# A two-layer graph kernel: when left rows are gathered, which loads go first, and who weighs the rows of the last stage

**Trace summary.** The page is one execution under the profiler, slowest core; times in us unless marked ns, Lnnn a source line. Parts: engine busy times, 40 slices in busy tenths (PEclk is TensorE's granted clock), DMA queues, the critical chain, the costliest instruction groups (busy, mean ns, idle before and its releaser), DMA issues.

```text
span 1255.2 us, 25203 instructions
## 1 busy us (share of the span) xinstructions
PE 860.5 (69%) x4120; PEld 582.2 (46%) x4120; DVE 938.3 (75%) x5837; ACT 759.1 (60%) x1249; POOL 748.7 (60%) x819
## 2 busy tenths in 40 slices
PE   3756777777877777768776777776235666677776
PEld 2533444444444444444444444444125566666665
DVE  6766778888888787878887878876334555599998
ACT  4768877888888787878787778873121111133331
POOL 4533445545454545454666566667777777777775
PEclk9777877878787778777778787876557767699998
DMA  7979999999999999999999999962222323333332
GB/s 237 328 249 365 419 394 391 364 387 365 372 378 361 357 369 358 372 379 364 377 370 376 360 370 383 384 256 48 54 51 59 65 64 65 63 71 71 70 72 58
DMA packets 68669, 329.39 MB, mean 262 GB/s; under 512 B 14994, under 2 KB 39956, under 8 KB 52244
## 3 DMA queue, kind: packets, MB, share of 16 engines
q1 hardware_dynamic: 48148, 285.69, 58.2%
q0 software_dynamic: 20480, 43.29, 15.0%
HBM read 316.08 MB, written 12.85 MB: 262 GB/s over the span
## 4 chain that ended last, share of the span: by engine, by line
POOL 31%; DMA 23%; issue 17%; DVE 16%; PE 10%; DVEq 2%; ACT 1%; POOLq 0%; SPq 0%; ACTq 0%
DMA G<-rows,gather_at 19%; POOL room L794 19%; POOL G L794 9%; PE bank L1018 4%; POOL rs L817 2%; DVE top L1181 2%; DMA rows<-stage 2%; DVE collect L1237 2%; DVE at L1184 1%; DMA room<-rows,edge_node 1%; PE bank L1073 1%; PE bank L1065 1%; PE bank L1108 1%; POOL invs L826 1%; PE bank L1101 1%
## 5 line engine op out<-in xcount | busy, mean ns | idle before, releaser
L910 ACT ACTIVATE summed_half<-room 128x4096 uint8<-128x4096 int32 x128 | 461.8, 3608 | 6.8 <-DVE edge_mid L1226 3.9
L794 POOL DMA_INDIRECT G<-rows,gather_at x320 | 310.0, 969 | 157.2 <-issue 84.7
L794 POOL DMA_INDIRECT room<-rows,edge_node x320 | 309.9, 968 | 94.1 <-issue 90.6
L1018 PE MATMUL bank<-room,planes 128*128 128x512 fp8e5 x1024 | 336.8, 485 | 0.0
L1018 PEld LDWEIGHTS bank<-room,planes 128*128 128x128 fp8e5 x1024 | 121.5, 119 | 196.4 <-issue 140.0
L1237 DVE TENSOR_SCALAR collect<-lane,edge_row,weight 128x128 f32<-128x128 f32 x640 | 177.1, 350 | 2.6 <-ACT weight L974 0.4
L892 ACT ACTIVATE away<-edge_mid,neg_mid 128x320 f32<-128x320 f32 x256 | 129.4, 553 | 81.7 <-DVE neg_mid L1332 74.5
L1101 PE MATMUL bank<-H,spread 128*128 (+1 forms) x640 | 108.4, 328 | 99.8 <-DVE spread L1230 99.8
L826 POOL TENSOR_TENSOR invs<-n2s,minus_half 128x2 f32<-128x2 f32 x64 | 52.4, 818 | 172.0 <-DVE n2s L1371 171.9
L974 ACT ACTIVATE weight<-logit 128x5 f32<-128x5 f32 x64 | 13.3, 208 | 230.3 <-DVE logit L1463 230.3
L1061 PE MATMUL bank<-count,tri 128*128 (+1 forms) x128 | 33.5, 332 | 169.5 <-DVE count L1310 169.5
(11 more groups left out here) (154 smaller groups left out, 1315.3 us busy)
## 6 DMA issues: line engine op xcount, KB each, us to landing
room<-in_adj SPq DMA_DIRECT2D x128, 2048.0 KB
G<-rows,gather_at POOLq DMA_INDIRECT x320
room<-rows,edge_node POOLq DMA_INDIRECT x320, 2.7
rows<-stage SPq DMA_DIRECT2D x16, 264.0 KB, 4.1
rows<-stage SPq DMA_DIRECT2D x64, 66.0 KB
out_rows<-hp SPq DMA_DIRECT2D x64, 64.0 KB
w0x<-in_w SPq DMA_DIRECT2D x1, 64.0 KB, 1.9
room<-in_wq SPq DMA_DIRECT2D x1, 64.0 KB, 2.1
```

The lines of the kernel that those rows point to most:

```text
L794: nc.gpsimd.indirect_dma_start(out=rows, out_offset=None, in_=table, in_offset=bass.IndirectOffsetOnAxis(ap=nodes, axis=0)).then_inc(lande ...
L910: nc.scalar.activation(summed_half[:], wide[:, par, h * HALF:(h + 1) * HALF], ACT.Copy, accum_out=entries[:, t, h:h + 1]).then_inc(halves_ ...
L1018: last = nc.tensor.matmul(words[par], planes[:, k], low_byte[:, par, k * WORDS:(k + 1) * WORDS], start=(k == 0), stop=(k == BITS - 1))
```

**Starting point.**

| | us |
|---|---|
| median of three runs | 1260.32 |
| the profiled execution | 1256.95 |
| its span | 1255.2 |
| front stage until the first tile of the steady stream | about 0 to 85 |
| GpSimd busy, of the span | 748.7 (60%) |
| VectorE busy, of the span | 938.3 (75%) |
| TensorE busy, of the span | 860.5 (69%) |
| one indirect gather, GpSimd | 0.96 |

**Computes.**

```python
h = relu(layernorm(x))
x = x + gat(h, adj, W, a)      # layer 0
h = relu(layernorm(x))
x = x + cosine(h, adj, Wq, Wk) # layer 1

def gat(x, adj, W, a):
    h = x @ W
    e = leaky(h @ a[:D] + (h @ a[D:]).T)
    att = softmax(where(adj > 0, e, -1e12), axis=1)
    return elu(att @ h)

def cosine(f, adj, Wq, Wk):
    raw = normalize(f @ Wk.T) @ normalize(f @ Wq.T).T
    p = softmax(where(adj > 0, raw, -9e15), axis=1) @ f
    p = has_edge * p + (1 - has_edge) * f
    return 0.5 * p + 0.5 * f
```

**Change tried.** Left rows of 30 tiles (60 gathers) are gathered in the stream, spread over its last 22 steps. Then 21 gathers go into the drain's steps and 7 behind them (14 tiles), and 20 tiles' gathers remain for the last stage. To make room, `h0` and `stage` of the front move into `room`, and `spread` shares the memory of `away`, so that ScalarE's next measurement waits for TensorE's reading of the marks. The first four adjacency halves are issued straight behind the loads of x and not between the stores of the front; the first halves are worked from group 4 on, not 8. In the last stage VectorE makes the one-hot of all five chunks in one unweighted operation, and ScalarE multiplies the gathered rows by their weights (five operations into `GW`).

```diff
-EARLY = 20
-AHEAD = 20
+EARLY = 30
+AHEAD = 14
+IN_DRAIN = (1, 1, 1, 1, 3, 4, 5, 5)
...
-        h0 = sb("h0", [P, 2, GROUP, D])
-        stage = sb("stage", [P, 2, GROUP, ROW])
+        h0 = room[:, 15 * D:(15 + 2 * GROUP) * D].rearrange("p (a k d) -> p a k d", a=2, k=GROUP)
+        stage = room[:, 23 * D:23 * D + 2 * GROUP * ROW].rearrange("p (a k r) -> p a k r", a=2, k=GROUP)
+        row_out = sb("row_out", [P, 2, ROW])
...
-        spread = sb("spread", [P, 2, EDGES])
+        spread = away
...
 SP
+            for t in range(2):
+                for h in range(2):
+                    load_half(t, t, h)
             for g in range(GROUPS):
                 store_h(g, g % 2)
-                if g % 2:
-                    load_half(g // 4, g // 4 % 2, g // 2 % 2)
+                if g > FREE and g % 2 and g < FREE + 8:
+                    load_half(g // 4 - FREE // 4 + 2, g // 4 % 2 ^ FREE // 4 % 2, g // 2 % 2)
...
 GpSimd
-            first = T - EARLY
+            first = 42
...
-            def step_early(s, ph):
-                step(s, (ph + first) % 2)
-                gather_left(s - first, ph)
+            done = 0
             for s in range(first, T):
-                step_early(s, (s - first) % 4)
+                step(s, s % 2)
+                upto = LEFT * EARLY * (s - first + 1) // (T - first)
+                gather_left(done, upto)
+                done = upto
...
-            done = EARLY
             for s in range(T, T + LAGS):
                 step(s, s % 2)
-                upto = EARLY + AHEAD * (s - T + 1) // LAGS
-                for t in range(done, upto):
-                    gather_left(t, t % 4)
-                done = upto
+                gather_left(done, done + IN_DRAIN[s - T])
+                done = done + IN_DRAIN[s - T]
+            gather_left(done, LEFT * (EARLY + AHEAD))
...
 ScalarE
-            FREE = 8
+        FREE = 4
...
-                    after(act, spread_ready, s - 4 + 1)
+                    after(act, spread_out, s - 4 + 1)
                     measure(s - 2, par, away_ready)
...
 ScalarE, last stage
-                        after(act, b_spread, s - 2 + 1)
+                        after(act, b_u, s - 2 + 1)
                         measure(s, par, b_away)
                     if due(s, 2):
                         after(act, b_dot, s - 2 + 1)
                         nc.scalar.activation(weight[:, par], logit[:, par], ACT.Exp).then_inc(b_weight, 1)
+                        after(act, b_weight, s - 2 + 1)
+                        after(act, b_sum, s - 4 + 1)
+                        for c in range(CHUNKS):
+                            last = nc.scalar.activation(GW[:, par, c, 0:D + 2],
+                                                        edges_of(s - 2, (ph - 2) % DEEP, c)[:, 0:D + 2], ACT.Copy,
+                                                        scale=weight[:, par, c:c + 1])
+                        last.then_inc(b_scaled, 1)
...
 TensorE, last stage
                         after(pe, b_collect, s - 3 + 1)
+                        after(pe, b_scaled, s - 3 + 1)
                         after(pe, b_out, s - 5 + 1)
                         for c in range(CHUNKS):
                             last = nc.tensor.matmul(agg[odd], collect[:, odd, c],
-                                                    edges_of(s - 3, (ph - 3) % DEEP, c)[:, 0:D + 2],
+                                                    GW[:, odd, c, 0:D + 2],
                                                     start=(c == 0), stop=(c == CHUNKS - 1))
...
 VectorE, last stage
-                        after(dve, b_weight, s - 3 + 1)
-                        weigh(s - 3, odd, range(CHUNKS), b_collect)
+                        after(dve, b_sum, s - 5 + 1)
+                        nc.vector.tensor_tensor(
+                            collect[:, odd], lane[:].unsqueeze(1).broadcast_to([P, CHUNKS, P]),
+                            edge_row[:, s - 3, :].unsqueeze(2).broadcast_to([P, CHUNKS, P]), ALU.is_equal) \
+                            .then_inc(b_collect, 1)
```

More of the change, by code:

```diff
@@ L201, in build @@
         flag = sb("flag", [P, 1], I32)
-        unread = h0[:].rearrange("p a k d -> p (a k) d")
+        unread = sb("unread", [P, 2, D])
         n2s = sb("n2s", [P, 2, 2])
@@ L206, in build @@
         kn_t = away[:, 0, 2 * D:3 * D]
-        qn_b = spread[:, 0, 0:CB]
+        qn_b = room[:, 0:CB]
         p_b = collect[:, 0, 0:4].rearrange("p c q -> p (c q)")
@@ L309, in build @@
         b_collect = sem("b_collect")
+        b_scaled = sem("b_scaled")
         b_sum = sem("b_sum")
@@ L365, in general_sync @@
         def general_sync(sp):
+            for k in range(4):
+                sp.wait_ge(l_gathered[k], 16 * LEFT * (EARLY + AHEAD) // 4)
             sp.wait_ge(g_dTc, 1)
@@ L671, in build @@
                    for c in range(CHUNKS)] for p in range(2)]
+        GW = room[:, T * LEFT * ROW + 12 * ROW:T * LEFT * ROW + 12 * ROW + 2 * CHUNKS * ROW] \
+            .rearrange("p (a c r) -> p a c r", a=2, c=CHUNKS)
+        product = room[:, T * LEFT * ROW + 24 * ROW:T * LEFT * ROW + 24 * ROW + CHUNKS * D] \
+            .rearrange("p (c d) -> p c d", c=CHUNKS)
         GR = room[:, T * LEFT * ROW:(T * LEFT + DEEP * (CHUNKS - LEFT)) * ROW] \
@@ L717, in step @@
                     after(sp, row_staged, s - 8 + 1)
-                    sp.dma_start(table1t[s - 8], stage[:, par, 0]).then_inc(stored1[par], 16)
+                    sp.dma_start(table1t[s - 8], row_out[:, par]).then_inc(stored1[par], 16)
             step(0, 0)
@@ L750, in _ @@
             nc.gpsimd.memset(stage[:], 1.0).then_inc(consts, 1)
-            pool.wait_ge(consts, 4)
+            nc.gpsimd.memset(row_out[:], 1.0).then_inc(consts, 1)
+            pool.wait_ge(consts, 5)
             nc.gpsimd.affine_select(out=ident[:], in_=ident[:], compare_op=ALU.not_equal, fill=1.0,
@@ L796, in gather, with gather_left @@
                     in_offset=bass.IndirectOffsetOnAxis(ap=nodes, axis=0)).then_inc(landed, 16)
-            def gather_left(t, ph):
-                after(pool, l_gathered[ph], (t - ph) * (16 * LEFT // 4))
-                for c in range(LEFT):
+            def gather_left(first, last):
+                for k in range(first, last):
+                    t, c, ph = k // LEFT, k % LEFT, k // LEFT % 4
+                    if c == 0:
+                        after(pool, l_gathered[ph], (t - ph) * (16 * LEFT // 4))
                     gather(GL[:, t, c], rows1[0:N // SIDES + 1, :], edge_node[:, t, c:c + 1], l_gathered[ph])
@@ L864, in _ @@
                     if s + EARLY + AHEAD < T:
-                        gather_left(s + EARLY + AHEAD, s % 4)
+                        gather_left(LEFT * (s + EARLY + AHEAD), LEFT * (s + EARLY + AHEAD + 1))
         @block.scalar
@@ L900, in _ @@
             norm_relu(1, 1)
-            act.wait_ge(consts, 5)
+            act.wait_ge(consts, 6)
             both(2, 0)
             both(3, 1)
-            pairs(act, 4, FREE, both)
             def add_half(t, par, h):
@@ L914, in _ @@
                 both(g, g % 2)
-                if g % 2:
-                    add_half(g // 4 - FREE // 4, g // 4 % 2, g // 2 % 2)
+                if g % 2 and g < FREE + 8:
+                    add_half(g // 4 - FREE // 4, g // 4 % 2 ^ FREE // 4 % 2, g // 2 % 2)
             stage_h(GROUPS - 2, 0)
@@ L930, in step @@
                     after(act, stored1[par], (s - 8 - par) * 8)
-                    nc.scalar.activation(stage[:, par, 0, 0:D], X[:, s - 8, :], ACT.Relu,
+                    nc.scalar.activation(row_out[:, par, 0:D], X[:, s - 8, :], ACT.Relu,
                                          bias=nm1[:, par:par + 1], scale=rs1[:, par:par + 1]) \
@@ L979, in _ @@
             pe.wait_ge(w_loaded, 80)
-            pe.wait_ge(consts, 5)
+            pe.wait_ge(consts, 6)
             nc.tensor.transpose(bank[4][:, 0:D], w0x[:, 0:D], ident[:])
@@ L1026, in _ @@
             both(3, 1)
-            pairs(pe, 4, FREE, both)
             pe.wait_ge(planes_ready, 1)
@@ L1030, in _ @@
                 both(g, g % 2)
-                if g % 2:
-                    spread_bits(g // 4 - FREE // 4, g // 4 % 2, g // 2 % 2)
+                if g % 2 and g < FREE + 8:
+                    spread_bits(g // 4 - FREE // 4, g // 4 % 2 ^ FREE // 4 % 2, g // 2 % 2)
             project(GROUPS - 1, (GROUPS - 1) % 2)
@@ L1056, in step @@
                     after(pe, u_ready, s - 10 + 1)
-                    nc.tensor.transpose(turned[par], stage[:, par, 0, 0:D], ident[:]).then_inc(f_turned, 1)
+                    nc.tensor.transpose(turned[par], row_out[:, par, 0:D], ident[:]).then_inc(f_turned, 1)
                 if due(s, 2):
@@ L1132, in keep_sources @@
                     .then_inc(sources_kept, 1)
-            dve.wait_ge(consts, 5)
+            dve.wait_ge(consts, 6)
             for k in range(BITS):
@@ L1402, in step @@
                     chain.need(half_at)
```

(11 more changed lines are left out.)

**After the run.** Change in run time: +0.54%.

The changed kernel took 1265.01 us (median of seven runs, 1263.74 to 1268.26); the kernel before, timed with it, 1257.61 us (median of seven runs). The ratio is 1.0054, 95% interval 1.0035 to 1.0073: slower by half a per cent. The spans of the two profiles, 1263.3 and 1255.2 us, differ by 8.1 us.

The account below looks back on a forecast made before the run. The prediction took GpSimd's gathers, at 1.26 us each, to set the time behind the stream. It summed 1260.3 - 25 + 4 + 3 + 0.5 to about 1242 us, 8 times in 10 between 1229 and 1256.

Parts of the forecast that it names:

- The early loads meet the same two buffers and a front that the engines pace, so the stream starts when it did: 0 us.: Front: the engines pace it, so issuing the first adjacency loads early leaves the stream's start unchanged, 0 us.
- Moving 20 gathers into the stream costs 4 us there.: Stream: three left gathers per step instead of two fit, but stand between two waits and share busy queues, plus 4 us.
- Behind the stream GpSimd sets the time, and 20 fewer gathers at 1.26 us bring 25 us, less 3 us of waits in the drain and 0.5 us in the tail.: Drain, last stage and tail: 20 fewer gathers save 25 us; waits for VectorE add 3 us, the tail half a us.
- The lighter VectorE in the last stage brings nothing, since three gathers of GpSimd take 3.8 us per tile.: Last stage: VectorE sheds about 1 us of some 3.5 us per tile, but GpSimd keeps the pace, so no gain.
- The strongest way to slower, 1268 us,: Stream: a longer norms-gathers-rows chain and ScalarE scaling delaying the gather ring eat the 25 us, 1268 us; slower had chance 0.09.

**Why the prediction was wrong.**

The main cause of the measured loss is the front. With the first adjacency loads issued straight behind x, 8 MB were in flight when the front's first stores of rows were issued; ScalarE waited 16.96 us for such a store to free its buffer, and the stream began at 99.61 us instead of 84.97. With only the front put back (loads between the stores, halves worked from group 8 on) the kernel took 1248.72 us, against 1265.01 us for the whole change: 16.3 us, more than the whole loss of 7.4 us, and the ratio to the kernel before went from 1.0054 to 0.9929. Of the 16.3 us, 13.0 lie ahead of the stream, which then began at 86.61 us.

- *"The early loads meet the same two buffers and a front that the engines pace, so the stream starts when it did: 0 us."* This step failed, and it decided the sign. The front is paced by its engines only while stores land in time: there are two buffers for the staged rows, a group takes some 3.7 us, and a store must land within about two groups; the first one took 22.5 us. In the trace before, stores already took 5.4 us in the median from 18 to 46 us with the halves coming one by one, and ScalarE had waited 2.27 us for one. I looked at what the loads wait for, not at who waits behind them. The term was 0 and measured 14.6 us. (The 1.6 us that stayed with the front put back are not explained; the staged rows still lay in other memory than before.)
- *Moving 20 gathers into the stream costs 4 us there.* It measured 11.0 us. That the gathers stand between two waits of the chain was rightly said, but the price was too low. The estimate took idle time of GpSimd, 2.6 us a step, as room for a third gather. That idle time is a wait for VectorE's norms, and the left gathers stood behind this wait, ahead of a result that VectorE needs in the same step: in the loop, not in the gap. VectorE's wait for that result rose from 1.5 to 21.8 us. With the left gathers issued ahead of the wait (front put back as well) the kernel took 1233.47 us instead of 1248.72, and the late part of the stream 268.1 us instead of 285.7. That the rows would share the busy DMA queues, the other half of the reason I gave, was not what cost: the same rows were moved in both.
- *Behind the stream GpSimd sets the time, and 20 fewer gathers at 1.26 us bring 25 us, less 3 us of waits in the drain and 0.5 us in the tail.* The path and the total held: from the last half to the end the kernel before took 409.1 us and the changed one 389.1 us, 20.0 us less where 21.5 were forecast. Two terms were off and nearly cancelled, which is luck: behind the last half there were 19 fewer layer-1 gathers, which brought 21.6 us, and one more of `G`; and GpSimd's waits for VectorE in the drain hardly changed, 7.4 us before and 7.8 after, where 3 us more were forecast.
- *The lighter VectorE in the last stage brings nothing, since three gathers of GpSimd take 3.8 us per tile.* This held: with the old last stage the kernel took 1246.53 us and with the new one 1248.72 us (front put back in both), and both profiles span 1247.0 us.
- *The strongest way to slower, 1268 us,* named the loop of norms, gathers and rows in the stream, at over a us in each of 22 steps, and scaling on ScalarE. The first half was near the truth for 11 us, half a us a step (the loop closes through the small power, not through the landed rows); the second cost nothing that can be told from zero. The front was not on the list at all, so that 1268 us lies near the measured 1265.01 by luck: with the front put back, the loop and the scaling together left the kernel at 1248.72 us.

The sum by what was measured: +14.6 in the front, +2.4 in the stream's middle, +11.0 in its late part, -20.0 behind it, together +8.1 us of span before rounding. The 2.4 us in the middle are not explained, but are no more than this stretch varies: it differed from before by -1.6, +1.1 and +2.6 us in the three kernels with the front put back, and by -1.5 us in the one with the loads on a second queue. (The terms of the forecast add up to 1242.8 us; the 1242 is rounded down.)

**What to carry to other kernels.**

In this kernel loads issued earlier were not free, because small stores had to get through behind them: look for the stores whose landing frees a buffer, and compare bytes in flight with the time that the buffer ring allows. Idle time of GpSimd was room for more gathers only on the near side of the wait that makes it; put the extra work ahead of the wait, and ahead of it in program order must not stand what another engine needs in the same step.

**What the runs showed of the hardware.**

In the changed kernel, with four halves of 2 MB ahead of them in the same queue, the first two stores of 264 KB took 22.5 and 19.7 us from issue to landing, and no row of theirs moved between 20 and 38 us. In the kernel in which ScalarE issued these loads on its own queue, the first two stores took 20.3 and 19.4 us, about the time of the 8 MB themselves (8.39 MB at 384 GB/s, the rate from 20 to 42 us in that kernel, is 21.8 us). A queue of its own did not protect them: from 28 to 41 us the stores' queue moved 357 packets and the loads' queue 357.

The Trainium skill, page "DMA: Bandwidth & Descriptors", section "Queues, rings and completion order", says that each DMA engine takes turns between its queues, one packet at a time. The trace agrees in that the two queues moved the same number of packets, 357 each; a packet of that page holds several descriptors, and the counts do not tell turns of one row from turns of several. An estimate by that rule: the loads' packets hold 8.39 MB / 576 = 14.6 KB each; if each of a store's 512 rows of 528 B lets one such packet pass first, 7.5 MB pass before the store is done, 19.5 us at 384 GB/s. The first store took 20.3 us, but part of the agreement is chance: no packet of its queue moved from 24 to 27 us, and 409 of its 512 rows had moved by 42 us, the rest when the loads were nearly through. The same section also says that a completion signal lands only after all earlier writes of its DMA engine, across its queues, which would give a like delay. Here the rows themselves were late, with 409 of 512 moved 18.8 us after the store's issue, and no run shows what the signal adds.
